# Where batch 1's q and k are made, and where their stacks are loaded, in the run-in of an eight-batch attention kernel

## What was changed

Only the written plan of two slots changes. In Y of iteration -1, q of batch 1 moves from beats 13 and 14 to 38 and 39, and k of batch 1 from 33 and 35 to 41 and 42. The loads of the first halves move from 36 and 38 to 45 and 46, so behind the MT at beat 43. The loads of the second halves leave this slot and stand at beat 7 of X of iteration 0, behind the MT of the second group. In that slot `k2` moves from beats 10 and 12 to 18 and 20, and `R1` from 20 to 22.

```
-    ("Y", -1): """0:dq1.1 0:dk1.1 8:v1.0 8:v1.1 9:L1> 10:t1.0> 11:t1.1> 13:q1.0> 14:q1.1> 33:k1.0> 35:k1.1> 36:dq1.0>
-            38:dk1.0> 38:dq1.1> 38:dk1.1>""",
-    ("X", 0): """0:dR 2:v1.0 3:v1.1 5:tc.0 6:tc.1 10:k2.0 12:k2.1 20:R1 31:dk2.0""",
+    ("Y", -1): """0:dq1.1 0:dk1.1 8:v1.0 8:v1.1 9:L1> 10:t1.0> 11:t1.1> 38:q1.0> 39:q1.1> 41:k1.0> 42:k1.1>
+            45:dq1.0> 46:dk1.0>""",
+    ("X", 0): """0:dR 2:v1.0 3:v1.1 5:tc.0 6:tc.1 7:dq1.1 7:dk1.1 18:k2.0 20:k2.1 22:R1 31:dk2.0""",
```

## The computation

```
x = layer_norm(hidden, ln1);  q, k, v = split(x @ c_attn_w + c_attn_b)
hidden += merge(softmax(q k^T / 4, causal) v) @ attn_proj_w + attn_proj_b
x = layer_norm(hidden, lnx);  q = x @ q_attn_w + q_attn_b
k, v = split(ctx @ x_kv_w + x_kv_b)
hidden += merge(softmax(q k^T / 4 + scorer_logits, tril k=2) v) @ x_proj_w + x_proj_b
x = layer_norm(hidden, ln2);  hidden += gelu(x @ fc_w + fc_b) @ mlp_proj_w + mlp_proj_b
```

## Where the time went without the edit

| | |
|---|---|
| median of 3 runs | 1208.4 us (1208.26 to 1210.92) |
| the profiled execution's own time | 1205.04 us |
| its span in the trace | 1203.3 us |
| TensorE busy | 1089.1 us, 91% of the span |
| VectorE busy | 792.5 us, 66% |
| ScalarE busy | 612.3 us, 51% |
| GpSimd busy | 441.2 us, 37% |
| mean granted TensorE clock | 0.977 of full speed |

### One profiled run, no edit

The page is one execution under the profiler, slowest core; times in us unless marked ns, Lnnn a source line. Parts: engine busy times, 40 slices in busy tenths (PEclk is TensorE's granted clock), DMA queues, the critical chain, the costliest instruction groups (busy, mean ns, idle before and its releaser), DMA issues.

```text
span 1203.3 us, 20614 instructions
## 1 busy us (share of the span) xinstructions
PE 1089.1 (91%) x7360; PEld 654.3 (54%) x7360; DVE 792.5 (66%) x1898; ACT 612.3 (51%) x1154; POOL 441.2 (37%) x805
## 2 busy tenths in 40 slices
PE   5659889899999999999999999999899999898877
PEld 2335546464556545674466645675466645464444
DVE  3448667777866777667876777767876677565223
ACT  1126455556644565545654575545744465455413
POOL 3204443435443523435343433435442342324220
PEclk9769999999999999999999999999999999999989
DMA  8951256271434535262254526253354412400000
GB/s 234 137 91 29 50 79 101 43 98 28 68 53 68 71 56 87 37 89 45 48 72 63 76 38 90 50 72 50 57 76 63 58 28 49 59 14 2 9 9 18
DMA packets 53528, 74.16 MB, mean 62 GB/s; under 512 B 9571, under 2 KB 27939, under 8 KB 53412
## 3 DMA queue, kind: packets, MB, share of 16 engines
q1 hardware_dynamic: 53428, 72.86, 39.1%
HBM read 17.45 MB, written 4.19 MB: 18 GB/s over the span
## 4 chain that ended last, share of the span: by engine, by line
PE 67%; DVE 12%; ACT 8%; issue 5%; DMA 4%; SPq 4%; POOL 2%; DVEq 0%; ACTq 0%; POOLq 0%
PE dense L536 16%; PE dense L530 14%; PE pv_out L608 11%; PE scores L594 8%; PE max_scores L574 8%; DVE row_max L810 4%; PE max_scores L577 3%; PE dense L524 3%; SPq L501 3%; DMA q_stack<-parts_q 2%; ACT inner L725 2%; ACT probs L699 1%; DMA q_stack<-max_rows 1%; PE dense L631 1%; DVE rest_k L843 1%
## 5 line engine op out<-in xcount | busy, mean ns | idle before, releaser
L699 ACT ACTIVATE probs<-scores 128x512 f32<-128x512 f32 (+3 forms) x768 | 383.4, 529 | 338.0 <-PE scores L594 334.0
L810 DVE TENSOR_REDUCE row_max<-max_scores 128x1 f32<-128x512 f32 (+6 forms) x1024 | 443.8, 481 | 138.7 <-PE max_scores L577 137.2
L968 POOL TENSOR_SCALAR_AFFINE_SELECT probs<-probs 128x256 f32<-128x256 f32 x512 | 215.6, 440 | 513.2 <-ACT probs L699 513.0
L574 PE MATMUL max_scores<-k_stack,q_stack 96*128 96x512 bf16 (+7 forms) x1024 | 284.5, 304 | 19.1 <-DVE row_max L810 15.1
L594 PE MATMUL scores<-q_stack,k_stack 98*128 98x512 bf16 (+7 forms) x1024 | 266.3, 301 | 32.8 <-ACT probs L699 17.7
L608 PE MATMUL pv_out<-probs,v_ones 128*32 128x512 f32 (+6 forms) x2048 | 166.5, 442 | 0.0
L574 PEld LDWEIGHTS max_scores<-k_stack,q_stack 96*128 96x128 bf16 (+1 forms) x1024 | 100.4, 98 | 95.5 <-issue 45.2
L594 PEld LDWEIGHTS scores<-q_stack,k_stack 98*128 98x128 bf16 (+1 forms) x1024 | 89.5, 98 | 97.4 <-ACT probs L699 28.7
L536 PE MATMUL dense<-mlp_w,inner 128*128 128x256 f32 x512 | 122.3, 385 | 9.4 <-DVE rest_k L843 4.2
L530 PE MATMUL dense<-feat_b,fc_w 128*128 128x512 f32 x256 | 125.0, 615 | 2.5 <-ACT rest_k L734 1.1
L536 PEld LDWEIGHTS dense<-mlp_w,inner 128*128 128x128 f32 x512 | 94.1, 190 | 29.3 <-DVE rest_k L843 5.4
(11 more groups left out here) (87 smaller groups left out, 1251.2 us busy)
## 6 DMA issues: line engine op xcount, KB each, us to landing
q_stack<-parts_q SPq DMA_DIRECT2D x192, 128.0 KB, 4.9
k_stack<-parts_k SPq DMA_DIRECT2D x192, 128.0 KB, 5.3
x_in<-in_x SPq DMA_DIRECT2D x8, 512.0 KB, 8.4
x_in<-in_ctx SPq DMA_DIRECT2D x8, 512.0 KB, 8.0
hidden<-in_x SPq DMA_DIRECT2D x8, 512.0 KB, 6.3
out_y<-hidden SPq DMA_DIRECT2D x32, 128.0 KB, 1.7
fc_w<-in_w_fc SPq DMA_DIRECT2D x1, 1024.0 KB, 10.1
mlp_w<-in_w_mlp SPq DMA_DIRECT2D x1, 1024.0 KB, 14.7
```

The costliest lines, as they stand in the source:

```text
L574: pe.matmul(max_scores[:, bank, c0:c0 + W[q]], queries[0:rows_, head, q * P:(q + 1) * P], keys[0:rows_, head, 0:W[q]], start=True, stop=False)
L699: nc.scalar.activation(probs[:, head % (2 * GH), c0:c0 + w], scores[:, part % EXP_BANKS, 0:w], ACT.Exp, scale=SCALE).then_inc(exp_done, 1)
L810: last = nc.vector.tensor_reduce(row_max[:, g % 2, c:c + 1], max_scores[:, part % MAX_BANKS, c0:c0 + W[q]], AX.X, ALU.max)
L968: nc.gpsimd.affine_select(out=v, in_=v, compare_op=ALU.is_ge, fill=0.0, base=q0 - kb * P + LAST[at.kind], pattern=[[0, 2], [1, P]], channe ...
```

## On the chip

The kernel now needs 0.78% less time.

The changed kernel took 1199.7 us (median of 4, 1197.22 to 1201.09) where the kernel before took 1208.33: 0.9922 of its time, interval 0.9898 to 0.9945. Run once more beside two experiments it took 1200.61, 0.9932 (0.9907 to 0.9957). The profiled execution took 1197.22, 7.8 less than the one before. The forecast was 1197.0.

The account below looks back on a forecast made before the run. Bound: TensorE, 91% busy, idle 12.6 us before the first S for maxima queued behind stack loads. Gains of 19.3 at group 0, 17.5 at group 1 and 11.5 left at group 2 gave 1208.4 - 11.4 = 1197.0; range 1190.5 to 1204.5.

Parts of the forecast that it names:

- The first M tile: Start of batch 0's M tiles: first halves landed at 36.54, so it runs near 36.6 and not 42.
- Rival C: Four projections before S of group 0 don't overlap, 4.5 us each: 5 us gained, 1203.4; chance 0.14.
- rival D: Nothing to see: the wait before S has another cause or the gain is lost next slot, 1208; chance 0.04.
- S of group 1: Second group's scores start when their maxima land, behind loads and x_in: 72.5 against 90.0, 17.5 early.
- The wait at k2.0: ScalarE at beat 18 waits 5 us for the second halves' last load, landing about 84; costs 5.2.
- rival B: Loads drain as fast as issued, last at 79, no wait at k2.0: 17 early, 1191.4; chance 0.16.
- The mis-sized term: From the second halves' last landing at 84 to S of group 2: 6.2 us, giving 90.2.
- The low clock: Bound on the path to S of group 0: projections at 2.6 us each make S 2.1 later.
- the bound of 60 for S of group 0: Latest start of the first scores: low-clock projections, a 3.54 us maxima transfer and 1 us of small waits.
- Rival E: In the queue, maxima land only with the loads following them, twice: slower, 1216.7; chance 0.08.
- Behind: After S of group 2: R1 later costs nothing, at most 1; the rest shifts whole, 11.5 us earlier.

Follow-up runs that it names:

- the spread version: Changed kernel with batch 1's loads spread in sixes between maxima, x_in after the second maxima, cross k half's load in the next slot: 1193.21 us, 0.9865; again 1191.45.
- one run behind: Changed kernel with all 24 loads of batch 1's stacks in one run after the first maxima, none after the second: 1212.09 us, 1.0006.
- made early: Changed kernel with q and k of batch 1 made at the old beats 13, 14, 33, 35, loads left in their new place: 1206.25 us, 0.9986.
- loads ahead: Changed kernel with batch 1's 24 loads in one run before the first maxima, at beat 42, q and k still made late: 1213.38 us, 1.0023.
- k2 early: Changed kernel with k2 put back at beats 10 and 12, loads left in their new place: 1209.00 us, 0.9986.
- x_in behind: Changed kernel with the context's turn at beats 8 and 9, so x_in's load follows the second maxima and the twelve loads: 1199.23 us, 0.9907.
- k2 late: Changed kernel with k2 of batch 0 moved from beats 18 and 20 to 26 and 28, loads unchanged: 1195.55 us, 0.9910.
- q half late: Changed kernel with the second q half's six loads moved from after the second group's maxima to after the third's: 1197.71 us, 0.9918.

## Afterwards

### Why the prediction was right, by its own steps

*The first M tile.* It ran at 38.68, not 36.6: the last transfer of the first k half took 10.7 us to land, not 8.4; why, with the same transfers ahead, stays open. It cost little further on, since the projections overlap as worked out: the maxima went out at 54.11 (53.4), needed 1.92 us (1.9) and S of group 0 began at 56.08 (55.3). Rival C is out, and so is rival D, as the ratio's interval ends at 0.9945. The chain of waits has the maxima's landing as its first row here; the second is ScalarE let in at k2.0, spoken of below:

```profile
54.11 1.92 DMA q_stack<-max_rows
...
85.54 0.70 ACT parts_k L721
```

*S of group 1* at 73.60 (72.5). x_in, issued just ahead, landed 7.6 us later, and the maxima 0.1 us behind it. The landing decided, as forecast.

*The wait at k2.0.* The second halves' last loads landed at 85.5 (84), and ScalarE stood 4.8 us (5). In the view of transfers (issued at 65.89 and about 74.2):

```profile
x_in<-in_x SPq DMA_DIRECT2D x1, 512.0 KB, 7.6
...
k_stack<-parts_k SPq DMA_DIRECT2D x2, 128.0 KB, 11.2
```

So rival B is out: the loads drain at 1.0 to 1.2 us for 128 KB where twelve or more stand in a row. By the prediction's estimate from the Trainium skill ("DMA: Bandwidth & Descriptors", "Why small descriptors are slow (HBM only)" with "Where 436 GB/s comes from") they would have landed as issued; the trace disagrees with that estimate.

*The mis-sized term* is the way from that landing to S of group 2: 8.2 us (85.5 to 93.70), not 6.2. In it k2.1 was entered with 1.75 and took 3.59: TensorE had stood 5.48 and 3.54 us in the 20 us before, and ran this stretch at 0.56 of its clock.

```profile
87.10:91.00 3.90, 3.87 (x7) 1.42 (x8) 1.54 (x5) 0.62 (x2) 1.15 (x1) 0.56 0.01 2
```

With 1.1 us late at group 1, 0.4 more at the landing and these 2.0, S of group 2 was 3.5 late (93.70 against 90.2), the gain there 8.05 and not 11.5; another 0.5 went until batch 1. In the profiled executions 7.8 us came of the 11.5. The medians differ by 8.6, nearer to the 11.4 forecast, since the median lies 3.3 us above the profiled execution in the kernel before and 2.5 in the changed one; that much of the closeness is luck.

*The low clock* was priced too low in the prediction's bounds as well. Its 2.6 us for a projection come from the row at 37.04, taken as one at the low clock; the mean granted clock from 37.0 to 42.2 was 0.71, and k2.1 at 0.56 took 3.59. So the bound of 60 for S of group 0 and rival C's 4.5 us a projection were too small. The sum didn't meet this there: the four projections ran in 1.93 us each.

*Rival E*, maxima landing only with the loads behind them, is out by the first maxima (1.92 us with twelve loads right behind) and by the spread version. *Behind*: the whole shift held for this kernel (7.55 at batch 1, 7.64 at the last x_in load). In the profiles of other runs it did not, but in the medians it held within some 3 us, as the last section shows.

### What to carry to other kernels

A small transfer on which the whole core waits pays for the drain of all that was issued ahead of it in its queue, which here was slower than the issue; put bulk loads behind it, in pieces that drain before the next such transfer. (Loads right behind cost it nothing with the queue empty ahead, 1.92 us, and perhaps 1.5 us with one load ahead.) A load that moves later also ends later: look for who must wait until it has been read, and move that with it (here k2, without which the ratio is 0.9986 and not 0.9922). And a wait costs more than its length when the next matmuls run at the low clock, as k2.1 did here (3.59 us, and 1.88 for k2.0 ahead of the wait).

### What the runs showed of the hardware that was not expected

The same work behind the change took different times. From the x_in load of one slot to the next (205.42 to 261.49 before) it took 56.1 us, and in the kernel with one run behind 59.5 (208.80 to 268.32), with the same idle times on TensorE (1.48 and 0.59 us) and the same instructions. The stretches around these idle times, before and then with one run behind, differ in the granted clock:

```profile
220.00:227.00 7.00, 5.85 (x47) 3.31 (x48) 5.15 (x15) 3.75 (x7) 3.33 (x7) 1.00 0.00 1
```
```profile
223.40:230.40 7.00, 5.34 (x35) 3.41 (x39) 4.97 (x12) 3.77 (x7) 3.43 (x8) 0.76 0.00 1
```

From the x_in load at 134.50 to that at 261.49 the kernel before took 127.0 us and the changed one 127.1 (126.94 to 254.04), in its second profile 128.6; made early took 132.6, loads ahead 132.5, k2 early and one run behind 132.4, x_in behind 131.3, and the rest 127.1 (k2 late) to 129.1 (q half late). So a profile can be off by up to 5.6 us behind the change, with the same work.

The plan alone doesn't set this. Each profile is one execution, and beside the last runs the kernel before itself took from 1205.29 us, at a mean granted clock of 0.977, to 1216.45 at 0.968. Its profiled execution (1205.04, 0.977) lies at the quick end, so sums from profile to profile make other runs look worse far behind the change. The medians go with the first S of batch 1 instead: for every run of the table the median's gain on the kernel before beside it is within 3.3 us of that shift. What decides the clock stays open.
